# One graph-transformer layer on one core: store waits at their readers, last variances in the last phase, slot table by scatters

## The edit

Three things are done. The waits for stores leave the ends of the first two blocks: they stand at the heads of the streams of the next phase that read or overwrite what the stores touch, and the last part of the load of `u` is issued after the last attention store. The last group of variances, deviations and inverse deviations goes from the end of the update to the last phase. The slot table's source and target are no longer summed by matmuls: DVE makes a record of four words for each edge (row, key, target) and its place, GpSimd writes the 22500 records to DRAM with 180 indirect scatters of 125 records each, and one load brings the table back; the matmuls of the counts stay.

```diff
@@ phase_project, SyncE, the block's end
-            sp.wait_ge(xn_stored, 32 * len(GROUPS))
-            sp.wait_ge(pad_stored, 48)
-            for s in range(4):
-                sp.wait_ge(stored[s], 32 * len(range(s, n_units, 4)))
-            for s in range(2):
-                sp.wait_ge(u_stored[s], 32 * (NT // 2))
@@ phase_project, GpSimd, after the pads
+            pool.wait_ge(table_made, EMPTY_MADE)
+            pool.dma_start(table_mid[0:SLOTS, :].rearrange("(p c) e -> p c e", p=P), table_empty[:, :, :]
+                           ).then_inc(table_moved, 16)
+            pool.iota(spare[:, :], [[1, EJ]], base=SLOTS, channel_multiplier=EJ,
+                      allow_small_or_imprecise_dtypes=True).then_inc(spare_ready, 1)
+            pool.wait_ge(table_moved, EMPTY_STORED)
+            pool.wait_ge(table_made, ENTRIES_MADE)
+            for j in range(EJ):
+                pool.indirect_dma_start(out=table_mid, out_offset=bass.IndirectOffsetOnAxis(place[:, j:j + 1], 0),
+                                        in_=entry[:, j, :], in_offset=None).then_inc(table_moved, 16)
+            pool.wait_ge(table_moved, SCATTERED)
+            pool.dma_start(table_in[:, :, :], table_mid[0:SLOTS, :].rearrange("(p c) e -> p c e", p=P)
+                           ).then_inc(table_moved, 16)
@@ phase_project, VectorE, before the sort
+            ch.link(dve.memset(table_empty[:, :, :], 0))
+            dve.memset(table_empty[:, :, 2:3].bitcast(F32), -1.0).then_inc(table_made, 1)
@@ phase_project, VectorE, after the sort and before the first one-hot tiles
+            row, target = entry[:, :, 0:1], entry[:, :, 2:3].bitcast(F32)
+            flat, column = inside[:, :], tmp[:, :]
+            ch.link(dve.tensor_scalar(flat, hi[:, :], float(NC), None, ALU.is_lt))
+            ch.link(dve.scalar_tensor_tensor(flat, rank[:, :], float(CAP * P), flat, ALU.is_lt, ALU.mult))
+            ch.link(dve.scalar_tensor_tensor(column, lo[:, :], float(NC), hi[:, :], ALU.mult, ALU.add))
+            dve.wait_ge(spare_ready, 1)
+            ch.link(dve.tensor_tensor(column, column, spare[:, :], ALU.subtract))
+            ch.link(dve.tensor_tensor(column, column, flat, ALU.mult))
+            ch.link(dve.tensor_tensor(place[:, :], column, spare[:, :], ALU.add))
+            ch.link(dve.tensor_tensor(column, code[:, :], dl[:, :], ALU.subtract))
+            ch.link(dve.tensor_scalar(column, column, 1.0, 0.0, ALU.subtract, ALU.max))
+            ch.add(dve.scalar_tensor_tensor(row, column.unsqueeze(2), N / P, srcf[:, :].unsqueeze(2), ALU.mult, ALU.add))
+            ch.add(dve.tensor_copy(target, dl[:, :].unsqueeze(2)))
+            ch.add(dve.tensor_scalar(entry[:, :, 3:4], dl[:, :].unsqueeze(2), 0.0, None, ALU.mult))
+            ch.link(dve.tensor_scalar(flat, bkt[:, :], 0.0, None, ALU.max))
+            dve.scalar_tensor_tensor(entry[:, :, 1:2], dl[:, :].unsqueeze(2), float(NB), flat.unsqueeze(2),
+                                     ALU.mult, ALU.add).then_inc(ch.sem, 1)
+            ch.n += 1
+            ch.wait()
+            dve.sem_inc(table_made, 1)
@@ phase_project, VectorE, the units; count_hots makes 2 of the 5 tiles of one_hots (targets and types)
-                        o = one_hots(dve, k, job[v % 2][:, jj, :], slice(JU * v + jj, JU * v + jj + 1))
+                        o = count_hots(dve, k, job[v % 2][:, jj, :], slice(JU * v + jj, JU * v + jj + 1))
...
-                    read_table(dve, ch, k, ps_src, ps_dst, typ, wcol).then_inc(slots_ready, 1)
+                    dve.wait_ge(table_moved, TABLE_LANDED)
+                    dve.tensor_copy(k["slot_row"][:, :], table_in[:, :, 0:1].rearrange("p c e -> p (c e)"))
+                    dve.tensor_copy(k["slot_key"][:, :], table_in[:, :, 1:2].rearrange("p c e -> p (c e)"))
+                    dve.tensor_copy(k["slot_dst"][:, :], table_in[:, :, 2:3].bitcast(F32).rearrange("p c e -> p (c e)")
+                                    ).then_inc(slots_ready, 1)
@@ phase_project, TensorE, the units; count_products is the third of the three products alone
-                        o = table_products(nc, job[v % 2][:, jj, :], ps_src, ps_dst, ps_cnt)
+                        o = count_products(nc, job[v % 2][:, jj, :], ps_cnt)
...
-            pe.wait_ge(u_evac, NT)
@@ phase_attend, SyncE and VectorE, the heads of their streams
+            for stored, count in k["stored_all"]:
+                sp.wait_ge(stored, count)
...
+            for stored, count in k["stored_all"]:
+                dve.wait_ge(stored, count)
@@ phase_attend, SyncE, in the loop over chunks (c == NCK - 1), and after the loop
-                    for i, (a, b) in enumerate(U_PARTS):
-                        copy_rows(sp, u[:, a:b, :], u_rows[:, a:b, :], k["u_landed"][i])
-            for s in range(2):
-                sp.wait_ge(att_stored[s], 16 * (NCK // 2))
+                    load_u(0)
+                    load_u(1)
+            load_u(2)
@@ phase_update, SyncE and GpSimd, ahead of their loads (GpSimd's one after that of bo)
+            for s in range(2):
+                sp.wait_ge(k["att_stored"][s], 16 * (NPAD // P // 2))
...
+            for s in range(2):
+                pool.wait_ge(k["att_stored"][s], 16 * (NPAD // P // 2))
@@ phase_update, ScalarE and VectorE, the ends
-            root(1)
...
-            variances(1)
-            inverse_roots(1)
+            ch.wait()
@@ phase_ffn, ScalarE, VectorE
             split_w_hi(act, 0)
+            deviations(act, k, 1)
...
+            variances(dve, k, 1)
             split_w_lo(dve, 0)
...
+                if n == 1:
+                    inverse_deviations(dve, ch, k, 1)
```

More of the change, by code:

```diff
@@ L209, in phase_project @@
     assert mem.cursor <= after_sort
+    SLOTS, EDGES = P * NC, EP * EJ
+    at = 2 * half
+    entry = mem.at("p_entry", [EP, EJ, 4], U32, at)
+    place = mem.at("p_place", [EP, EJ], U32, at + 16 * EJ)
+    spare = mem.at("p_spare", [EP, EJ], F32, at + 20 * EJ + 16)
+    inside = mem.at("p_inside", [EP, EJ], F32, at + 24 * EJ + 32)
+    table_in = mem.at("p_table_in", [P, NC, 4], U32, at + 28 * EJ + 48)
+    table_empty = mem.at("p_table_empty", [P, NC, 4], U32, at + 28 * EJ + 48 + 16 * NC)
     tmp, mv, rstd = keep["hi"], keep["mv"], keep["rstd"]
     k = keep
+    table_mid = io["table"]
     y_mid, u_mid, rc_mid = io["y"], io["u"], io["rc"]
@@ L237, in phase_project @@
         tr_done, xT_hi_ready, xT_lo_ready = sem("tr_done"), sem("xT_hi_ready"), sem("xT_lo_ready")
-        xn_stored = sem("xn_stored")
+        xn_stored = k["xn_stored"]
         gemm_done, act_evac, dve_evac = sem("gemm_done"), sem("act_evac"), sem("dve_evac")
-        stored = [sem(f"stored{s}") for s in range(4)]
-        pad_zero, pad_stored = sem("pad_zero"), sem("pad_stored")
+        stored = k["stored"]
+        pad_zero, pad_stored = sem("pad_zero"), k["pad_stored"]
         dve_step = sem("dve_step")
@@ L246, in phase_project @@
         rc_landed = sem("rc_landed")
+        table_made, table_moved, spare_ready = sem("table_made"), sem("table_moved"), sem("spare_ready")
+        EMPTY_MADE, ENTRIES_MADE = 1, 2
+        EMPTY_STORED, SCATTERED, TABLE_LANDED = 16, 16 + 16 * EJ, 32 + 16 * EJ
         g_landed = [sem(f"g_landed{s}") for s in range(NRAW)]
@@ L250, in phase_project @@
         u_evac = sem("u_evac")
-        u_stored = [sem(f"u_stored{s}") for s in range(2)]
+        u_stored = k["u_stored"]
+        k["stored_all"] = [(xn_stored, 32 * len(GROUPS)), (pad_stored, 48)]
+        k["stored_all"] += [(stored[s], 32 * len(range(s, n_units, 4))) for s in range(4)]
+        k["stored_all"] += [(u_stored[s], 32 * (NT // 2)) for s in range(2)]
         ov = {n: sem("ov_" + n) for n in ("ready", "used", "table", "slots", "idx", "got", "hi", "lo", "mm", "old",
@@ L392, in _ @@
                 with sp.If(rd < n - 1):
+                    for s in range(2):
+                        sp.wait_ge(u_stored[s], 32 * (NT // 2))
                     sp.wait_ge(ov["slots"], rd + 1)
@@ L835, in _ @@
                     pe.wait_ge(base_read, 1)
-                    for o_, n_ in tables:
+                    for o_, n_ in tables[2:]:
                         table(o_, zero16[:, 0:n_], zero16[:, 0:o_.shape[1]], start=True)
@@ L855, in _ @@
                 with pe.If(rd < n - 1):
+                    pe.wait_ge(u_evac, NT)
                     for o_, n_ in tables[:2]:
@@ L860, in _ @@
                             pe.wait_ge(ov["ready"], EJ * rd + JU * j + (jj + 1))
-                            table_products(nc, job[jj][:, 0, :], ps_src, ps_dst, None).then_inc(ov["used"], 1)
+                            table_products(nc, job[jj][:, 0, :], ps_src, ps_dst).then_inc(ov["used"], 1)
                     for o_, n_ in tables[:2]:
@@ L915, in phase_attend @@
         t_done, t_evac, o_done, o_evac = (sem(n) for n in ("t_done", "t_evac", "o_done", "o_evac"))
-        att_stored = [sem(f"att_stored{s}") for s in range(2)]
+        att_stored = k["att_stored"]
```

(65 more changed lines are left out.)

## The program it belongs to

```python
xn = layernorm(x)
u = xn @ root + bias                       # relational graph convolution, 8 types
for r in range(8):
    mask = (edge_type == r)
    sums = segment_sum(xn[src] * mask, dst, 1250)
    cnt = segment_sum(mask, dst, 1250)
    u = u + (sums / maximum(cnt, 1)) @ weight[r]
z = concatenate([u, xn]) @ w_gate + b_gate
h = tanh(u) * z + xn * (1 - z)
q, k, v = xn @ Wq + bq, xn @ Wk + bk, xn @ Wv + bv        # 16 heads of 64
attn = softmax(relu(q @ rf.T) . relu(k @ rf.T) * 64 ** -0.5)   # heads against heads, per node
x = x + h + (attn @ v) @ Wo + bo
y = layernorm(x)                            # the FFN has a sequence of one step from zero state
x = x + sigmoid(o(y)) * tanh(sigmoid(i(y)) * tanh(c(y)))
```

## Where the time went without the edit

| what | value |
|---|---|
| median time, 3 runs | 2537.96 us |
| time of the profiled execution | 2532.49 us |
| its span in the profile | 2530.8 us |
| TensorE busy with matmuls | 2435.8 us (96%) |
| granted TensorE clock, mean | 0.986 |
| VectorE, ScalarE, GpSimd busy | 41%, 27%, 23% |
| stretch 1900 to 1920 us: all engines | 0.00 us busy |
| stretch 1900 to 1910 us: DMA share, rate, granted clock | 0.95, 197 GB/s, 0.50 |

### Its profile

How to read it: one execution, slowest core, us unless ns; L and a number is a source line. 1 busy time by engine, 2 the same in 40 slices (tenths; PEclk the granted TensorE clock), 3 DMA queues, 4 the chain that set the end, 5 groups by cost and what they waited for, 6 DMA issues and landing times. The chain is left out here.

```text
span 2530.8 us, 33050 instructions
## 1 busy us (share of the span) xinstructions
PE 2435.8 (96%) x13860; PEld 1946.4 (77%) x13860; DVE 1037.4 (41%) x2063; ACT 674.8 (27%) x873; POOL 573.2 (23%) x488
## 2 busy tenths in 40 slices
PE   7999999999999999999999999989986999899998
PEld 5877777777777777788888777766765777677776
DVE  6364433434310011334445666544462763433223
ACT  2211111111111111233444443346640121222111
POOL 0000000000077760222223433324422521000001
PEclk9999999999999999999999999999997999899999
DMA  8322222222222223467677777764438533422202
GB/s 240 102 75 78 74 79 74 85 94 86 75 81 82 79 85 125 140 194 219 219 222 229 234 233 245 242 164 142 130 85 229 134 102 98 122 80 81 76 5 73
DMA packets 150730, 329.64 MB, mean 130 GB/s; under 512 B 40288, under 2 KB 77297, under 8 KB 146098
## 3 DMA queue, kind: packets, MB, share of 16 engines
q1 hardware_dynamic: 112336, 211.33, 28.2%
q0 software_dynamic: 38112, 115.90, 14.9%
q10 hardware_dynamic: 130, 0.27, 0.0%
HBM read 234.74 MB, written 92.69 MB: 129 GB/s over the span
## 5 line engine op out<-in xcount | busy, mean ns | idle before, releaser
L45 PE MATMUL p_ring<-p_whi,p_xT_hi 128*125 128x512 f32 x1760 | 703.7, 400 | 4.7 <-DVE p_wlo L415 3.6
L46 PE MATMUL p_ring<-p_wlo,p_xT_hi 128*125 128x512 f32 x1760 | 693.9, 394 | 0.0
L47 PE MATMUL p_ring<-p_whi,p_xT_lo 128*125 128x512 f32 x1760 | 693.5, 394 | 0.0
L47 PEld LDWEIGHTS p_ring<-p_whi,p_xT_lo 128*125 128x125 f32 x1760 | 326.9, 186 | 83.1
L45 PEld LDWEIGHTS p_ring<-p_whi,p_xT_hi 128*125 128x125 f32 x1760 | 326.6, 186 | 83.1 <-issue 3.9
L46 PEld LDWEIGHTS p_ring<-p_wlo,p_xT_hi 128*125 128x125 f32 x1760 | 326.8, 186 | 77.1
L459 POOL DMA_INDIRECT p_grow<-mid_y,slot_row x180 | 216.5, 1203 | 517.8 <-PE p_ps_t L805 464.0
L415 DVE TENSOR_TENSOR p_wlo<-p_raw,p_whi 128x1024 fp32r<-128x1024 f32 x104 | 127.0, 1223 | 497.3 <-ACT p_whi L411 497.3
L496 ACT ACTIVATE p_stage<-p_ring 125x512 f32<-125x512 f32 x160 | 95.5, 597 | 762.6 <-PE p_ring L47 762.6
L674 DVE SCALAR_TENSOR_TENSOR p_glo<-p_grow,slot_rc,p_ghi 128x1024 fp32r<-128x1024 f32 x180 | 230.3, 1280 | 128.9 <-ACT p_ghi L506 128.4
L506 ACT ACTIVATE p_ghi<-p_grow,slot_rc 128x1024 fp32r<-128x1024 f32 x180 | 201.3, 1145 | 265.0 <-PE p_ps_t L805 162.6
(11 more groups left out here) (203 smaller groups left out, 3006.0 us busy)
## 6 DMA issues: line engine op xcount, KB each, us to landing
p_raw<-in_w SPq DMA_DIRECT2D x25, 2048.0 KB, 9.8
mid_y<-p_stage SPq DMA_DIRECT2D x160, 240.0 KB
raw<-in_w SPq DMA_DIRECT2D x10, 2048.0 KB, 10.3
mid_tm<-p_stage SPq DMA_DIRECT2D x60, 240.0 KB
a_qk<-mid_qkT SPq DMA_DIRECT2D x20, 512.0 KB, 5.5
mid_qkT<-p_stage SPq DMA_DIRECT2D x64, 125.0 KB
a_v<-mid_tm SPq DMA_DIRECT2D x80, 64.0 KB, 2.7
mid_attnT<-a_att SPq DMA_DIRECT2D x10, 512.0 KB, 3.7
```

Source lines behind the costliest of these rows:

```text
L45: nc.tensor.matmul(out, a[0], b[0], start=first, stop=False)
L46: nc.tensor.matmul(out, a[0], b[1], start=False, stop=False)
L47: return nc.tensor.matmul(out, a[1], b[0], start=False, stop=last)
```

## Measured

The kernel now needs 1.0% less time.

The changed kernel takes 2509.28 us (median of 5 runs, 2506.92 to 2516.04), 0.9897 of the time before, 95% interval 0.9874 to 0.992: about 1% faster, some 20 to 32 us.

The account below looks back on a forecast made before the run. The prediction took TensorE, busy 96% of the span, to bound the kernel. Its terms, 25 - 5 + 13 + 3 + 2 = 38 us, took 2538 to 2500 us, in a range of 2484 to 2516.

Parts of the forecast that it names:

- The table frees TensorE of 25 us: Count stage: dropping the source and target products saves 31 us over 180 columns, taken as 25 us for less hidden weight loads.
- The records delay the first count product by 4 us, and some clock: 5 us: Before the first job: about 13 new DVE operations make TensorE wait some 4 us, then run at lower clock: minus 5.
- The clock: After TensorE's wait of some 4 us before the first job, it runs a while at the lower clock; together minus 5.
- The scatters are off the path: Between the sort and the reading of the table lie some 535 us, so GpSimd's scatters do not delay the kernel.
- The way to a slower kernel: Scatters over 3 us each; at 4 us the table lands some 190 us late, about 2690 us; chance of slower 0.03.
- The second border gives 13 us: Opening of the update: TensorE starts some 20 us earlier, but 3 MB of u delay the first tiles; 13 us counted.
- The give-back: Head of the update: the remaining 3 MB of u delay the first tiles of xn, x and z; sized at 7 us.
- The first border gives 3 us: First border, 7.0 us: the store's landing goes, but the next chunk's load still waits for it; 3 us gained.
- The moved variances give 2 us: Last border, 6.3 us: the variances and roots took about 1.9 us there, so moving them gains 2 us.

## Review

### Why the prediction was right in direction and range, and where its sum was off

The forecast was 2500 us, 38 us less; 2509.28 us was measured, about 29 us less. The cause of the measured gain is that 360 small matmuls left TensorE: with only the table put back on matmuls the kernel took 2533.0 us, 0.9988 of before, against 0.9897 with the whole change.

- *The table frees TensorE of 25 us.* Measured 25.2 us: the stage from the first to the last small product shrank from 537.8 to 512.6 us. I had counted 31 us and taken some off because the count products that remain would cost more alone. They did: by distances of starts, summed over the 90 units, the four removed products of a unit had cost 29.3 us, and the two that remain cost 8.0 us instead of 5.6. That leaves 26.8 us. Whether their weight loads are the reason, no run shows. The 24 large products of a unit took 5.64 us, 5.65 before, in all units but the first.
- *The records delay the first count product by 4 us, and some clock: 5 us.* Measured 4.0 us, from 157.9 to 161.9 us: the sort ended 0.9 us later, the thirteen operations between its end and the first one-hot tile took 4.4 us, and fewer one-hot tiles gave 1.2 us back. The clock was undersized: the first unit behind this wait took 8.1 us instead of 5.7, at a granted clock of 0.50. These 2.3 us stand inside the 25.2, so the two terms are 27.5 and 6.3 us, and the table's net gain is 21.2 us where 20 were forecast.
- *The scatters are off the path.* They run from 162.1 to 444.7 us, about 1.6 us each; the load of the table was issued at 447.6 us, and VectorE read it at 675.7 us without a wait. The way to a slower kernel (over 3 us each) did not come.
- *The second border gives 13 us: this step failed.* The border itself opened 20.4 us earlier for TensorE's wait (25.2 to 4.8 us), as forecast: the last attention stores landed 6.5 us after their issue instead of 22.9. The give-back was named too, as the 3 MB of `u` ahead of the first tiles, but sized at 7 us. It was 17.0 us: the update's first to last matmul took 258.3 instead of 241.3 us, so that with 1.2 us lost in attend 2.2 us remain. The DMA engines were full from the last attention stores on (a busy share of 0.98 from 1870 to 1880 us); in the kernel after, the first ten-microsecond stretches of the update were:

```profile
1880.00:1890.00 10.00, 10.00 (x40) 8.18 (x39) 1.20 (x1) 2.89 (x3) 2.38 (x3) 0.81 1.00 224
1890.00:1900.00 10.00, 10.00 (x49) 8.11 (x49) 0.00 (x0) 1.00 (x1) 0.00 (x0) 1.00 1.02 237
1900.00:1910.00 10.00, 6.54 (x33) 5.16 (x31) 0.00 (x0) 0.00 (x0) 0.03 (x1) 1.00 1.04 203
1910.00:1920.00 10.00, 0.72 (x2) 0.63 (x3) 6.81 (x5) 1.86 (x2) 5.69 (x2) 0.56 0.93 366
```

  The columns after the stretch's length are busy time of PE, PEld, DVE, ACT and POOL with counts, then the granted TensorE clock, the DMA share and GB/s. The DMA share is 0.93 to 1.04 (1 is full), and TensorE runs dry at 1906.6 us with nothing else busy. At some 220 GB/s, 3 MB of `u`, 1.5 MB of the first tile, 1 MB of attention tiles and 0.5 MB of bias make 27 us, an estimate from these rates; the first tile's rows of `x` (`xx` in the traces) were used 29 us after their load was issued. The Trainium skill, "DMA: Bandwidth & Descriptors", section Issuing engines are not separate DMA queues, says that transfers issued by different engines run on the same 16 DMA engines and interleave; the trace agrees, GpSimd's attention tiles of 500 KB took 17.9 us to land in this stretch, where SyncE's attention chunks of 512 KB took 5.6 us over the whole run. During the wait the granted clock falls to 0.50, its lower level (0.56 over the last of these stretches), and the next dozen products start 0.43 us apart instead of 0.23, which costs some 2.5 us, an estimate from these distances. TensorE's waits for low parts (the low halves of a tile's factors, which VectorE makes only after its work on an earlier tile) are 14.7 us longer than before, 17.5 against 2.8; with the slower products that is about the 17.0 us. The runs showed that order and megabytes both count: with the tiles' inputs put ahead of `u` and the weights the kernel took 2506.0 us, and the wait only moved to a later tile (13.6 us); with the weights alone issued one tile later, and `u` still ahead, it took 2502.7 us in one execution, and the wait behind `u` was 14.8 us; with the inputs ahead and the 4 MB of weights issued five tiles later it took 2492.3 us, the wait for low parts shrank to 1.4 us, and the update took 243.0 us.
- *The first border gives 3 us.* It gave 1.4 to 1.9 us (TensorE's wait 7.0 to 5.1 us).
- *The moved variances give 2 us.* They gave nothing: 6.3 us before and after, because they were not on the path that opens the border: this step failed too. GpSimd entered the next phase 5.1 us after it began to issue the last store, and VectorE was done before TensorE's first product there in both kernels, by 1.8 us before and 3.7 us after. With the stores issued by SyncE the wait was 3.1 us, and VectorE was then done only 0.5 us ahead. By these rows the move could pay together with that change; no run shows it.

So the gain in the trace, 24.9 us, is 25.2 - 4.0 for the table and about 4 us for everything at the borders, where 18 us were forecast. The time lies inside the range of 16 us either way because the table's terms came out nearly as counted; the borders alone were out by 14 us.

### What to carry to other kernels

A wait at a phase border is also a pause in which the queue empties: before pricing its removal, sum the megabytes between there and each later need and divide by the rate that the trace shows; what lands too late becomes a wait in the next phase, unless the loads needed first go first and others are taken out of the stretch. Price a removed matmul by the distance of starts, not by its duration, and at a border take time only from the engine that leaves its block last.

### What the runs showed of the hardware that was not expected

- GpSimd entered the next block 4.6 us after the issue of its last store had ended (2140.2 to 2144.8 us; 4.6 us in the kernel before too), with no busy instruction between. With these stores issued by SyncE, TensorE's wait at that border fell from 6.3 to 3.1 us.
- VectorE and GpSimd hold each other up when both work on tiles in SBUF, and in the rows of the first tile the one that began later was drawn out. VectorE's 125x1024 difference of two SBUF tiles began 0.04 us ahead of a GpSimd add and took 1.22 us, and that add 3.39 instead of 2.40 us; VectorE's product of two SBUF tiles, begun inside the same add, took 2.12 us, against 1.22 us without one. VectorE's sum with one operand in PSUM took 1.22 us even beside it. The Trainium skill, "SBUF — State Buffer", section Who interferes with whom, states that a VectorE instruction with two SBUF inputs contends with a GpSimd instruction that reads SBUF; these rows agree. This is part of the way from a tile's landing to a product: 9.3 us from the first GpSimd add to the product that waited in the changed kernel.
- An indirect scatter of 125 records of 16 bytes costs GpSimd 1.22 us and 0.3 us of idle time between two, against 0.99 us and 0.3 us for an indirect gather of 4-byte words.
